# Gated attention of a two-layer transformer: four tiles of a block worked in one run instead of tile by tile

**Profile.** One profiled execution on the slowest core, in us unless ns is written; L12 is line 12 of the kernel. 1 busy time (PEld: TensorE's weight loads), 2 busy tenths in 40 slices (PEclk: granted clock), 3 DMA queues, 4 the chain that ended last, 5 costly groups with the idle time before them and its releaser, 6 DMA issues.

```text
span 891.0 us, 13671 instructions
## 1 busy us (share of the span) xinstructions
PE 877.0 (98%) x4932; PEld 714.9 (80%) x4932; DVE 621.0 (70%) x1172; ACT 400.6 (45%) x660; POOL 348.7 (39%) x334
## 2 busy tenths in 40 slices
PE   9999999999999999999999999999999999999996
PEld 8887888876888888888768887888877888888885
DVE  5956755587987798798679747766688787644333
ACT  5654434445444633643565556252532364322223
POOL 0402200015776444444233463725348332734342
PEclk9999999999999999999999999999999999999998
DMA  8542031204100000000010210010300554241421
GB/s 292 183 121 96 20 87 37 83 14 107 48 25 1 0 1 1 1 1 0 1 48 1 69 40 1 1 48 2 119 25 1 171 180 135 61 130 48 141 95 48
DMA packets 43541, 55.26 MB, mean 62 GB/s; under 512 B 6449, under 2 KB 24658, under 8 KB 43474
## 3 DMA queue, kind: packets, MB, share of 16 engines
q1 hardware_dynamic: 41650, 50.16, 18.0%
q0 software_dynamic: 1824, 4.22, 1.4%
HBM read 43.83 MB, written 10.53 MB: 61 GB/s over the span
## 4 chain that ended last, share of the span: by engine, by line
PE 69%; DVE 4%; issue 2%; ACT 2%; POOL 0%; DVEq 0%; ACTq 0%
PE ps L41 15%; PE ps L43 15%; PE ps L42 15%; PE ps L2400 8%; PE ps L2401 8%; DVE acc L1775 2%; PE ps L2537 2%; PE ps L2446 1%; PE ps L2544 1%; PE ps L2519 1%; PE ps L2625 0%; PE ps L2506 0%; PE ps L2479 0%; DVE junk L1956 0%; ACT fjunk L959 0%
## 5 line engine op out<-in xcount | busy, mean ns | idle before, releaser
L1775 DVE SCALAR_TENSOR_TENSOR acc<-ps,gu_scale,acc 128x512 f32<-128x512 f32 x264 | 197.5, 749 | 48.3 <-ACT acc L1477 27.6
L2400 PE MATMUL ps<-xt_hi,gu_val 128*128 128x512 f32 x352 | 140.7, 400 | 2.1 <-PEq L169 0.4
L2401 PE MATMUL ps<-xt_lo,gu_val 128*128 128x512 f32 x352 | 137.5, 390 | 0.0
L2300 POOL TENSOR_TENSOR fsg<-fsg,acc 128x512 f32<-128x512 f32 x44 | 59.0, 1341 | 107.8 <-DVE acc L1775 103.8
L1477 ACT ACTIVATE acc<-ps,gu_scale 128x512 f32<-128x512 f32 x88 | 60.6, 689 | 89.0 <-PE ps L2401 88.8
L2400 PEld LDWEIGHTS ps<-xt_hi,gu_val 128*128 128x128 f32 x352 | 66.0, 188 | 27.1 <-DVE acc L1775 11.1
L2401 PEld LDWEIGHTS ps<-xt_lo,gu_val 128*128 128x128 f32 x352 | 66.2, 188 | 12.1
L2305 POOL TENSOR_TENSOR fh_lo<-fsg,fh_hi 128x512 fp32r<-128x512 f32 x44 | 59.0, 1341 | 42.7 <-ACT fh_hi L1489 42.7
L41 PE MATMUL ps<-dn_hi,fh_hi 128*128 128x512 f32 x172 | 67.7, 393 | 0.0
L2366 POOL TENSOR_TENSOR mh_lo<-mh,mh_hi 128x512 fp32r<-128x512 f32 x31 | 41.0, 1321 | 68.1 <-ACT mh_hi L1705 67.9
L42 PE MATMUL ps<-dn_hi,fh_lo 128*128 128x512 f32 x172 | 67.2, 390 | 0.0
(11 more groups left out here) (323 smaller groups left out, 2177.5 us busy)
## 6 DMA issues: line engine op xcount, KB each, us to landing
mw_raw<-in_w SPq DMA_DIRECT2D x16, 512.0 KB, 3.9
a_nib<-in_gate_up_packed SPq DMA_DIRECT2D x88, 64.0 KB, 2.6
x<-x SPq DMA_DIRECT2D x16, 256.0 KB, 3.2
mw_raw<-x SPq DMA_DIRECT2D x8, 512.0 KB, 4.3
out<-mw_raw SPq DMA_DIRECT2D x8, 512.0 KB, 3.0
xt_raw<-in_xT SPq DMA_DIRECT2D x3, 1024.0 KB, 5.0
x<-in_x SPq DMA_DIRECT2D x3, 1024.0 KB, 5.6
a_nib<-in_down_packed SPq DMA_DIRECT2D x8, 256.0 KB, 3.3
```

Source lines behind the costliest of these rows:

```text
L1775: dve.scalar_tensor_tensor(out=a[:, :], in0=ps[:, FG + c, :], scalar=gu_scale[:, part * IT + j, c:c + 1], in1=a[:, :], op0=ALU.mult, op1=A ...
L2300: pool.tensor_tensor(f_sg[k % 2][:, :], f_sg[k % 2][:, :], acc[1][k % 2][:, :], ALU.mult).then_inc(s_h, 1)
L2400: pe.matmul(ps[:, FG + c, :], gu_val[:, o, c, :], xt_hi[b % 2][:, c, :], start=True, stop=False)
L2401: pe.matmul(ps[:, FG + c, :], gu_val[:, o, c, :], xt_lo[b % 2][:, c, :], start=False, stop=True).then_inc(s_gu, 1)
```

**Timings so far.**

- median of three runs: 894.0 us (893.59 to 894.66)
- profiled execution: its own time: 892.89 us
- profiled execution: span of the trace: 891.0 us
- TensorE (PE) busy: 877.0 us, 98% of the span
- VectorE (DVE) busy: 621.0 us, 70%
- ScalarE (ACT) busy: 400.6 us, 45%
- GpSimd (POOL) busy: 348.7 us, 39%
- mean granted TensorE clock: 0.997
- gated attention: about 508 to 700 us of the span

**Task.**

```python
def _gla_chunk(q, k, v, gf):                 # chunks of C = 64 tokens
    Bc = jnp.cumsum(gc, axis=2)
    def step(S, inp):
        qh, kh, vh, Bh = inp
        Blast = Bh[:, -1, :]
        D = Bh[:, :, None, :] - Bh[:, None, :, :]
        A = jnp.einsum('bid,bjd,bijd->bij', qh, kh, jnp.exp(D))
        A = jnp.where(tril, A, 0.0)
        o_intra = jnp.einsum('bij,bjv->biv', A, vh)
        o_inter = jnp.einsum('bid,bdv->biv', qh * jnp.exp(Bh), S)
        kd = kh * jnp.exp(Blast[:, None, :] - Bh)
        S_new = S * jnp.exp(Blast)[..., None] + jnp.einsum('bjd,bjv->bdv', kd, vh)
        return (S_new, o_intra + o_inter)
...
q = jax.nn.softmax(x @ Wq.T, axis=-1)        # 32 features
k = jax.nn.sigmoid(x @ Wk.T)
v = x
gf = jax.nn.log_sigmoid(-k)
o = _gla_chunk(q, k, v, gf)
go = o @ Wog.T + x @ Wig.T
on = o * lax.rsqrt(jnp.mean(o * o, axis=-1, keepdims=True) + EPS) * g_norm_w
o = on * (go * jax.nn.sigmoid(go))
return o @ Wo.T
```

**Change tried.** All four tiles of a block go through each step together. Keys and queries are transposed together (128 columns hold both), four transposes for the block, and four more for the state queries; ScalarE takes them in three copies; the four tiles' scores fill one PSUM bank and are masked by one VectorE operation; the state parts of all tiles are one run of 32-row products that begins each bank's accumulation, and the value products follow. The outputs stand in four banks by channel chunk, and ScalarE, VectorE and GpSimd take them by chunk instead of by tile. A batch's final state, which nothing uses, is no longer computed. On TensorE the next block's transposes move ahead of the last output-gate step, the remaining output projections of the previous block follow the outputs in one run, and the square totals come as four in a row after two output-gate steps. On the other engines the work that was threaded between tiles now stands before or behind whole blocks.

```diff
# ScalarE
-            def take_pairs(n, t):
-                i = TB * n + t
-                act.wait_ge(s_ftt, i + 1)
+            def take_keys(n):
+                act.wait_ge(s_ftt, n + 1)
...
+                act.activation(keys_t[:, :], ps[:, F, :], ACT.Copy).then_inc(s_pt, 1)
+                act.activation(queries_t[0:2 * DK, :], ps[2 * DK:P, F, :], ACT.Copy).then_inc(s_pt, 1)
+
+            def take_queries(n):
...
+                act.activation(q_rows[min(n, 1)][:, :], ps[:, q_rows_bank(n), :], ACT.Copy).then_inc(s_qt, 1)
...
             for n in range(NBLK):
-                for t in range(TB):
...
-                    o_high(n, t)
                 if n == 0:
-                    exponentials(1)
+                    rows.squares(act, LAST, range(2))
+                o_high(n, 0)
+                o_high(n, 1)
+                if n == 0:
+                    weight_high(WOG)
+                o_high(n, 2)
+                o_high(n, 3)
+                if n == 0:
+                    take_qk(1)
+                    rows.squares(act, LAST, range(2, TB))
                 elif n < LAST:
+                    for c in range(KC):
+                        x_high(NBLK + n + 1, c)
                     take_qk(n + 1)
+                else:
+                    pair_weights(0)
+                    upper_half(0)
+                    upper_half(1)
...
                 p_high(n, 2)
+                if n < LAST:
+                    take_keys(n + 1)
+                    take_queries(n + 1)
                 silu(n, 3)
# VectorE
-            def mask(n, t):
...
+            def mask(n):
+                dve.wait_ge(s_a, n + 1)
+                dve.tensor_tensor(at[:, :, :], ps[:, AS, :].rearrange("p (t s) -> p t s", t=TB),
+                                  const.upto[:, :].unsqueeze(1).to_broadcast([P, TB, P]), ALU.mult).then_inc(s_at, 1)
+
+            def next_states(n):
...
+                dve.wait_ge(s_in, n)
+                for t in range(new_states(n)):
...
-                for t in range(TB):
-                    mask(n, t)
-                    next_state(n, t)
-                    if t:
-                        o_low(n, t - 1)
-                    if 0 < n < LAST:
-                        x_low(NBLK + n + 1, t)
...
+                next_states(n)
+                mask(n)
+                if n == 0:
+                    for i in range(2 * (IT - ROWS_LAST), 3 * TB + 1):
+                        rows.step(dve, LAST - 1, i)
+                if n == 1:
+                    rows.add_residual(dve, LAST, 0)
+                if n:
+                    residual(n - 1, 0)
+                o_low(n, 0)
+                o_low(n, 1)
+                if n == 0:
+                    weight_low(WOG)
+                o_low(n, 2)
+                o_low(n, 3)
+                if n == 0:
+                    rows.mean_square(dve, LAST)
...
+                    if n == LAST:
+                        rank(0, 1 + t)
                     if n:
...
-                o_low(n, TB - 1)
-                if n == 0:
-                    q_shift(1)
-                    k_sigmoid(1)
                 if n == LAST:
-                    rank(0, 6)
-                    rank(0, 7)
+                    for t in range(TB + 1, NT8):
+                        rank(0, t)
# GpSimd
-            def join_o(n, t):
-                i = TB * n + t
-                pool.wait_ge(s_ol, i + 1)
+            def join_o(n, j):
+                pool.wait_ge(s_ol, KC * n + j + 1)
                 pool.wait_ge(s_p, KC * n)
-                tile = slice(t * P, (t + 1) * P)
-                pool.tensor_tensor(o_f[:, :, tile], o_hi[:, :, tile].bitcast(F32), o_lo[:, :, tile].bitcast(F32), ALU.add).then_inc(s_of, 1)
-
-            def sum_squares(n, t):
-
-                i = TB * n + t
-                q = sq[t % 2]
+                pool.tensor_tensor(o_f[:, j, :], o_hi[:, j, :].bitcast(F32), o_lo[:, j, :].bitcast(F32), ALU.add).then_inc(s_of, 1)
+
+            def sum_squares(n, j):
+
+                i = KC * n + j
+                q = sq[j % 2] if j else sq_sum
                 pool.wait_ge(s_of, i + 1)
-                if i >= 2:
-                    pool.wait_ge(s_ss, i - 1)
-                pool.tensor_tensor(q[:, :, :], o_f[:, :, t * P:(t + 1) * P], o_f[:, :, t * P:(t + 1) * P], ALU.mult).then_inc(s_osq, 1)
-                pool.wait_ge(s_osq, i + 1)
-                pool.tensor_tensor(q[:, 0:2, :], q[:, 0:2, :], q[:, 2:4, :], ALU.add).then_inc(s_osh, 1)
-                pool.wait_ge(s_osh, i + 1)
-                pool.tensor_tensor(q[:, 0, :], q[:, 0, :], q[:, 1, :], ALU.add).then_inc(s_osc, 1)
+                if j == 0:
+                    pool.wait_ge(s_ss, n)
+                ins = pool.tensor_tensor(q[:, :], o_f[:, j, :], o_f[:, j, :], ALU.mult)
+                if j:
+                    ins.then_inc(s_osq, 1)
+                    pool.wait_ge(s_osq, (KC - 1) * n + j)
+                    pool.wait_ge(s_osc, i)
+                    ins = pool.tensor_tensor(sq_sum[:, :], sq_sum[:, :], q[:, :], ALU.add)
+                ins.then_inc(s_osc, 1)
...
-                    if n == 0 and t == 0:
-                        rows.inverse_rms(pool, LAST)
-                    if n == LAST and t == 0:
-                        for u in range(3):
-                            scatter(0, u)
-                    elif n == LAST:
-                        scatter(0, 2 + t)
+                if n == 0:
+                    rows.inverse_rms(pool, LAST)
+                if n == LAST:
+                    for u in range(NT8 - 2):
+                        scatter(0, u)
# TensorE
-            def transpose_features(n, t):
-                i = TB * n + t
+            def transpose_features(n):
...
-                pe.transpose(ps[0:2 * DK, F, 0:P], k_pair[:, t, :, :].rearrange("p a d -> p (a d)"), const.ident[:, :])
-                pe.transpose(ps[0:2 * DK, F, P:2 * P], q_pair[:, t, :, :].rearrange("p a d -> p (a d)"), const.ident[:, :])
-                pe.transpose(ps[:, F, 2 * P:3 * P], q_state[:, t, :, :].rearrange("p r d -> p (r d)"), const.ident[:, :]).then_inc(s_ftt, 1)
+                else:
+                    outputs_left(TB * n)
+                for t in range(TB):
+                    ins = pe.transpose(ps[:, F, t * P:(t + 1) * P], kq_pair[:, t, :, :, :].rearrange("p b a d -> p (b a d)"), const.ident[:, :])
+                ins.then_inc(s_ftt, 1)
+                for t in range(TB):
+                    ins = pe.transpose(ps[:, q_rows_bank(n), t * P:(t + 1) * P], q_state[:, t, :, :].rearrange("p r d -> p (r d)"), const.ident[:, :])
+                ins.then_inc(s_qst, 1)
...
-            def scores(n, t):
-                i = TB * n + t
-                pe.wait_ge(s_pt, i + 1)
-                pe.wait_ge(s_at, i)
...
-                pe.matmul(ps[:, AS, P:2 * P], pair_t[t % 2][:, 0, :], pair_t[t % 2][:, 1, :], start=True, stop=True).then_inc(s_a, 1)
+            def scores(n):
...
+                for t in range(TB):
+                    ins = pe.matmul(ps[:, AS, t * P:(t + 1) * P], keys_t[:, t * P:(t + 1) * P], queries_t[:, t * P:(t + 1) * P],
+                                    start=True, stop=True)
+                ins.then_inc(s_a, 1)
+
+            def outputs_of_states(n):
+                pe.wait_ge(s_s, states_before(n + 1))
...
+                tiles = range(1 - n % 2, TB)
+                for t in tiles:
+                    for j in range(KC):
+                        d = slice(j * DK, (j + 1) * DK)
+                        ins = pe.matmul(ps[:, j, t * P:(t + 1) * P], state[(t - 1) % TB][d, :], q_rows[min(n, 1)][d, t * P:(t + 1) * P],
+                                        start=t == tiles[0], stop=False, skip_group_check=True)
+                ins.then_inc(s_in, 1)
+
+            def outputs(n):
+                pe.wait_ge(s_at, n + 1)
+                for t in range(TB):
+                    for j in range(KC):
+                        ins = pe.matmul(ps[:, j, t * P:(t + 1) * P], x[n][:, t, j * P:(j + 1) * P], at[:, t, :],
+                                        start=False, stop=True, skip_group_check=True)
                 ins.then_inc(s_o, 1)
...
-            def total_squares(n, t):
-                i = TB * n + t
-                pe.wait_ge(s_osc, i + 1)
-                outputs_left(min(i + 2, TB * n + TB))
-                pe.matmul(ps[:, square_bank(n), SQ_COL + t:SQ_COL + t + 1], sq[t % 2][:, 0, :], const.ones[:, 0:1], start=True, stop=True).then_inc(s_ss, 1)
+            def total_squares(n):
+                pe.wait_ge(s_osc, TB * n + TB)
+                pe.wait_ge(s_at, n + 1)
+                for t in range(TB):
+                    ins = pe.matmul(ps[:, AS, SQ_COL + t:SQ_COL + t + 1], sq_sum[:, t * P:(t + 1) * P], const.ones[:, 0:1], start=True, stop=True)
+                ins.then_inc(s_ss, 1)
...
-                for t in range(TB):
-                    if t == 0:
-                        transpose_features(n, 0)
```

(189 more changed lines are left out.)

160 lines of the change are left out of this document (63 added, 97 removed).

**Predicted.** TensorE was taken to set the pace in the gated attention, through its instruction spacing and any new wait. 894 - 6.5 - 1 - 1.5 + 3.5 gave about 888 us, 8 times in 10 between 882 and 897.

**Effect.** New time over old: 1.0041, so close to no change.

The changed kernel is slower: 897.8 us (median; 897.41 to 898.97) against 894.0 us, a ratio of 1.0041 with a 95% interval of 1.003 to 1.0051. The profiled execution of the changed kernel took 898.97 us, with a span of 897.2 us and a mean granted clock of 0.989 (before: 891.0 us and 0.997).

The account below looks back on a forecast made before the run.

Parts of the forecast that it names:

- the whole-block work is 6.5 to 7.5 us shorter: TensorE's gated attention: a block takes 7.6 us instead of 9.2, 6.5 us less in all, plus 1 us at wide matmuls.
- the 1 us for the fewer switches of form: TensorE's gated attention: 1 us saved because wide matmuls no longer follow a switch of form.
- GpSimd's sums of squares: Block 0: eleven GpSimd operations, some 15 us, before the square totals, against 11 us of TensorE work; stall 3 to 4 us.
- the count of waits: Gated attention: one new TensorE stall expected, 3 to 4 us in block 0; none in blocks 1 to 3 from GpSimd.
- The last block's idle 1.5 us may go too: Last block's start: TensorE's 1.5 us idle may vanish because the mask no longer stands behind other VectorE work.
- The sum: Whole kernel: 894 - 6.5 - 1 - 1.5 + 3.5, about 888 us, the 3.5 being block 0's stall.
- The stated way to the slower side: Four block starts: whole-block handoffs stall TensorE about 2.5 us each, later scatters delay selected rows; about 898 us; slower 0.20.
- The rival: From the experiments, gated attention: long runs of small products lower the clock or cost time by themselves; no chance given.

Follow-up runs that it names:

- the kernel whose clock did not fall: Changed kernel with weights split early, block 1 input parts before residual, last residuals before rankings, block 0's fourth input-gate step before square totals: 890.53 us, ratio 0.9961.

**Why the prediction was wrong.**

The forecast was 888 us; the kernel took 897.8 us, 0.4% slower than the 894.0 us before. The main cause: TensorE's work became 7.5 to 8 us shorter, but the other engines now get a block's outputs late and all at once, so TensorE stood still 7.9 us longer in the gated attention (10.33 us of waits in the trace, 2.46 before) and lost about another 5.4 us at the 1.2 GHz level behind three of those waits. With the largest waits cut by order alone, with the same instructions on every engine, the whole-block kernel took 890.53 us, under the 894.16 us of before. In its trace the gated attention is 8.1 us shorter than in the changed kernel; 3.2 us of that are waits (7.1 us are left), and the rest is the clock, which no longer fell there.

- **That the whole-block work is 6.5 to 7.5 us shorter on TensorE was right, at its upper end.** A block's attention work takes 7.5 us by starts where four tiles took 9.2 us. The whole is 8.1 us by the account of the traces before and after, which holds the estimate of the clock, and 7.5 us by that of the kernel whose clock did not fall. No run prices the 1 us for the fewer switches of form by itself.
- **That GpSimd's sums of squares, 14 to 15 us long, end last in block 0 and cost 3 to 4 us was right in size and missed in place.** In the changed kernel they cost nothing, because another wait had already held TensorE. With that one taken away the sums took 14.2 us and TensorE waited 3.60 us for them.
- **The step that failed is the count of waits.** The prediction priced one engine, GpSimd, in one block, and did not follow what else now stands in the queues in front of the outputs' takers. Waits came at three places where it had none: 4.57 us in block 0, where ScalarE and VectorE split the output-gate weights between the second and the third part of the outputs; 2.13 us in block 1, where a residual of the FFN (1.33 us, and its statistics 0.69) stands ahead of the low parts of the next block's input; 1.47 and 2.00 us in the last block, where a ranking of the router, 3 to 4 us of VectorE, stands ahead of each residual. Before the change VectorE and ScalarE had such work threaded between tiles, while TensorE did the next wide product. After it they idle until a block's outputs are there (ScalarE 7.38 us, VectorE 5.95 us in block 0) and then have everything to do at the same moment.
- **"The last block's idle 1.5 us may go too" was wrong.** The wait for the mask did go, but the two waits for residuals came in its place, 3.47 us together.
- **The price of a wait was mis-sized.** The sum took 3.5 us for a wait of 3.5 us. In the changed kernel's trace a wait of 4.57 us was followed by 5.5 us in which wide matmuls started 0.43 us apart instead of 0.23 us, which costs about 2.5 us more. The kernel before, with a single wait of 6.70 us put in, lost 8.4 us. When the wait for GpSimd's sums was cut from 3.62 to 0.91 us, 5.3 us came back, although other waits grew by as much as this one shrank.
- **The stated way to the slower side named the right time, 898 us, by another mechanism, so its number was luck.** It put the waits at the starts of the blocks, where ScalarE copies keys and queries out of PSUM, VectorE masks, and the states follow one another. In the changed kernel none over 0.2 us stood there; all came behind the outputs. The later scatters did not delay the selected rows in the changed kernel.
- **The rival, that long runs of small products lower the clock by themselves, does not hold.** The tile-by-tile kernel showed the same low spell behind a wait put into it, and the whole-block kernel with its largest waits cut ran the gated attention of its profile at a granted clock of 1.00, as before. In one profile, with a ranking moved as well, the clock fell where small products followed a wait of only 0.91 us; what part the small products had in that one spell stays open.

One thing stays open: how much of the 7.5 us could be had. After the waits above were cut, others stood behind them: 0.55 and 1.84 us for the last splits of GpSimd and VectorE in the last block, 1.82 us for the gather of the selected rows, 1.09 us for the features of block 1. Moving one ranking ahead of the outputs as well left the time at 890.28 us.

**What to carry to other kernels.**

When small steps are gathered into a block, count what every other engine has in its queue between the moment the block's results are there and the moment the busiest engine needs them; a queue that was threaded between tiles becomes a serial chain, and work that needs none of the results belongs in front of it. A wait that is taken away may only uncover the next one, so list all chains that end near the same point before pricing one. And price a wait of some microseconds on TensorE with the low clock behind it, here 1.7 to 2.5 us on top of it (8.4 us lost with a wait of 6.70 us; the estimate behind the wait of 4.57 us).

**What the runs showed of the hardware.**

**The clock falls behind a wait, but behind one of 2 us or less only sometimes.** Behind waits of 2.12, 2.13, 2.58, 3.60, 3.62, 4.57, 4.58 and 6.70 us the granted clock fell to the 1.2 GHz level each time. The wait of 2.00 us in the last block was followed by 0.63 us matmuls in the changed kernel (first two rows), and by matmuls at full clock in the kernel with the weight split early, where the same two waits of 1.47 and 2.00 us stood (next two rows, and its stretch). A wait of 1.84 us was followed by a granted clock of 0.91 in two kernels and of 1.00 in a third; one of 0.91 us by either level.

```profile
676.35 0.79 PE L41 MATMUL ps<-xt_hi,gw_hi 128*128 128x512 f32 x1 [2.00 <-DVE x L1883]
...
676.94 0.63 PE L42 MATMUL ps<-xt_hi,gw_lo 128*128 128x512 f32 x1
```

```profile
676.09 0.50 PE L41 MATMUL ps<-xt_hi,gw_hi 128*128 128x512 f32 x1 [2.00 <-DVE x L1882]
676.43 0.40 PE L42 MATMUL ps<-xt_hi,gw_lo 128*128 128x512 f32 x1
```

```profile
670.00:690.00 20.00, 16.96 (x77) 13.80 (x78) 19.62 (x57) 2.61 (x4) 17.39 (x17) 1.00 0.01 1
```

The Trainium skill says under "TensorE: Matmul & The Clock Gate", section "What's actually happening", that the throttled state is the default and activity releases it. The traces agree: the clock is at the upper level through 190 us of dense work before the change, where no wait is longer than 1.50 us, and every stretch at the lower level in the gated attention begins within a wait or less than 3 us behind one.

**A VectorE operation on two SBUF operands and a GpSimd operation beside it hold each other up.** The router's product took 0.68 us beside a scatter of GpSimd and 2.67 us beside its arithmetic on SBUF. The split of the 128x2048 weights took 2.28 us with GpSimd idle. In the kernel before it began 0.16 us ahead of a join of GpSimd and took 2.28 us again, and the join 3.24 us instead of 1.30. In the changed kernel it began 0.14 us behind a squaring of GpSimd and took 3.04 us, and the join that GpSimd began beside it 3.31 us. The Trainium skill says under "SBUF — State Buffer", section "SBUF: two separate sides", that the two engines share a port pair under an exclusive lock, which whichever starts first holds for its whole instruction, and that a VectorE operation with two SBUF inputs takes it against a GpSimd operation that reads SBUF. The durations of the split and the joins agree with that: what began second ended late.
